# A state-space layer and a mixture of experts in one kernel: the first expert unit half a round earlier, 71 units instead of 72, one bias product, 14 of 16 token groups finished among the units

### What is the reference?

```python
# x: (32, 256, 128) float32, 8192 tokens of 128 features
def layer_1(x):                                  # recurrence over 256 time steps
    Bx = einsum('bsi,ni->bsn', x, B_w)
    state = tanh(exp(-min(A, 10)) * state + Bx[:, t])      # for t = 0 ... 255
    return einsum('bsn,on->bso', states, Wo) + bo

def layer_2(x):                                  # 8 experts, each token goes to its best 2
    logits = x_flat @ gate_w.T
    top_v, top_i = top_k(logits, 2); probs = softmax(top_v)
    for each expert e:                           # wg, wu: (512, 128), wd: (128, 512)
        hidden = silu(x_flat @ wg[e].T) * (x_flat @ wu[e].T)
        acc += weight[e][:, None] * (hidden @ wd[e].T)
    return acc

x = x + layernorm(layer_1(layernorm(x)))
x = x + layernorm(layer_2(layernorm(x)))
```

### What was edited?

Unit 0 now runs in the third and fourth quarter of round 8, so unit n runs in the half round before its old one, and 27 units instead of 26 lie in the rounds. For that, the first table is made in round 7 (its products between the rounds 7 and 8), and unit 0's first weight parts are made after step 4 of round 8. The 72nd unit is dropped, since 8 experts can fill at most 71 units; its spare result rows are set to zero by one transfer instead. The bias, before two one-row products that add its high and its low part, becomes one product with two rows. Groups 12 and 13 are finished during units 69 and 70 instead of behind the last one, and their power moves ahead of the gather of group 15; group 14's squares and statistics move into the last turns.

```diff
+    MU = MT - 1
-    R0, UPR = 9, 2
+    R0, UPR = 8, 2
+    AHEAD_OF = UPR * R0 + 1
-    SQUARES_AT = (50, 52, 54, 56, 58, 62, 67)
-    FINISH_AT = (58, 60, 62, 64, 66, 69)
+    SQUARES_AT = (50, 52, 54, 56, 58, 62, 65)
+    FINISH_AT = (57, 59, 61, 63, 65, 67, 69)
-    OUT_AT = (64, 66, 68, 70, 74, 77)
+    OUT_AT = (63, 65, 67, 69, 71, 73, 76)
-    POWERS = {9: (0, 1), 10: (2, 3), 11: (4,), 13: (5,), NG - 1: (6,)}
+    POWERS = {9: (0, 1), 10: (2, 3), 11: (4,), 13: (5,), 14: (6,)}
...
         def turn_of(c, q):
-            return UPR * (c - R0) + q // 2 if c >= R0 else None
+            n = UPR * c + q // 2 - AHEAD_OF
+            return n if n >= 0 else None
...
-        TURNS = MT + 2
-        FIRST_ALONE = UPR * (NG + LAST - R0)
+        TURNS = MU + 2
+        FIRST_ALONE = UPR * (NG + LAST) - AHEAD_OF
...
 # SyncE
-                    sp.dma_start(bo_row[:], bo.rearrange("(a d) -> a d", a=1)).then_inc(small_in, 16)
+                    sp.dma_start(bo_row[:], bo.rearrange("(a d) -> a d", a=1).broadcast_to([2, D])).then_inc(small_in, 16)
-            for n in range(MT):
+            for n in range(MU):
...
-            for n in range(MT, MT + XB):
+            for n in range(MU, MU + XB):
                 store_rows(n - XB)
+                if n == MU + XB - 1:
+                    sp.dma_start(y_sorted[ROWS - UR:ROWS, :].rearrange("(p a) d -> p (a d)", a=2), zero[:, 0:2 * D]
+                                 ).then_inc(y_st[MU % YB], 16)
 # GpSimd
-            powers(NG - 1)
 # TensorE
+                if table_at(c - 1) == 0:
+                    table_rows(0)
                 turn(turn_of(c, 0), 0)
                 if valid(c - 1):
                     pe.wait_ge(h_ok, TPT * GT * c)
                     wait_for(pe, x1_ok, GT * (c - 2))
-                    for h in range(2):
-                        pe.matmul(tiles4(ps, 3 - u), ones_r[:], bo_parts[:, h:h + 1, :].broadcast_to([1, GT, D]),
-                                  start=h == 0, stop=False)
+                    pe.matmul(tiles4(ps, 3 - u), ones_r[:], bo_parts[:].broadcast_to([2, GT, D]), start=True, stop=False)
...
-                    if c >= R0:
+                    if c > R0:
                         pe.wait_ge(xe_hi, turn_of(c, 0) + 2)
                         pe.wait_ge(xe_lo, turn_of(c, 0) + 2)
...
-                if table_at(c - 1) is not None and table_at(c - 1) < NF - 1:
+                if table_at(c - 1) is not None and 0 < table_at(c - 1) < NF - 1:
                     table_rows(table_at(c - 1))
 # ScalarE
                         if n == 0 and half == 0 and part == 0:
                             xe_high(0)
-                            part_high(0)
...
                 step(4)
+                if c == R0:
+                    part_high(0)
...
-            for n in range(FIRST_ALONE, MT):
+            for n in range(FIRST_ALONE, TURNS):
...
+                if n == MU - 1:
+                    squares(NG - 2)
-            for g in range(2 * len(SQUARES_AT), NG):
-                squares(g)
+            squares(NG - 1)
 # VectorE
                             xe_low(0)
-                            part_low(0)
...
-                if table_at(c - 1) is not None and table_at(c - 1) < NF - 1:
+                if table_at(c - 1) is not None and 0 < table_at(c - 1) < NF - 1:
                     table_holds(table_at(c - 1), STEPS_OF[table_at(c - 1)])
...
                 step(5)
+                if c == R0:
+                    part_low(0)
...
                 step(12)
                 add_x(2)
+                if table_at(c) == 0:
+                    table_holds(0, STEPS_OF[0])
...
                 step(15)
+                if table_at(c) == 0:
+                    table_made(0)
...
             for n in range(FIRST_ALONE, TURNS):
...
                 for b, at in enumerate(FINISH_AT):
                     if at <= n < at + GT // 2:
                         finish(b, (2 * (n - at), 2 * (n - at) + 1))
+                if n == MU:
+                    dve.wait_ge(mixed, NG - 1)
+                    spread_one(NG - 2)
-            dve.wait_ge(mixed, NG - 1)
-            spread_one(NG - 2)
-            finish(len(FINISH_AT))
             g = NG - 1
             dve.wait_ge(gath[g % 2], 16 * 2 * GT * (g // 2 + 1))
```

More of the change, by code:

```diff
@@ L86, in build @@
         assert FIRST[f + 1] <= 4 * COUNTED[f] - 7 and FIRST[f + 1] % PACK == 0
-        assert UPR * (COUNTED[f + 1] + 6 - R0) <= FIRST[f + 1]
+        assert UPR * (COUNTED[f + 1] + 6) - AHEAD_OF <= FIRST[f + 1]
     STARTED = (10, 12, 14, 15, NG)
@@ L113, in build @@
     assert all(m >= n + XB for m, n in zip(OUT_AT, FINISH_AT))
+    assert MU - 1 >= done_by(NG - 2)
     RW, PROB = D + 1, D
@@ L155, in build @@
         a_col = sb("a_col", [P, 1])
[L156 to L159, removed]
+        bo_sum = sb("bo_sum", [2, 1])
+        bo_row, bo_low = sb("bo_row", [2, D]), sb("bo_low", [2, D])
+        bo_high, bo_parts = sb("bo_high", [2, D], F32R), sb("bo_parts", [2, 1, D], F32R)
+        ones_r = sb("ones_r", [2, P], F32R)
         BwT, WoT = sb("BwT", [P, P]), sb("WoT", [P, P])
@@ L292, in unit_exists @@
         def unit_exists(n):
-            return not isinstance(n, int) or 0 <= n < MT
+            return not isinstance(n, int) or 0 <= n < MU
         def in_rounds(eng, body):
@@ L641, in _ @@
             pe.wait_ge(prep_c, 4)
-            pe.wait_ge(bo_ok, 6)
+            pe.wait_ge(bo_ok, 8)
             bx_group(0)
@@ L704, in unit_starts @@
                     t_x(0)
-                if n < MT and n % PACK == 0:
+                if n < MU and n % PACK == 0:
                     for j, e in enumerate(experts_of(pe, n // PACK)):
@@ L866, in _ @@
             pe.wait_ge(x1_ok, GT * NG)
-            for n in range(FIRST_ALONE, MT + 1):
+            for n in range(FIRST_ALONE, MU + 1):
                 alone(n)
@@ L1110, in _ @@
             dve.wait_ge(bo_ok, 3)
-            dve.tensor_copy(ones_r[:], ones_f[0:1, :]).then_inc(bo_ok, 1)
-            dve.tensor_copy(bo_parts[:, 0, :], bo_row[:]).then_inc(bo_ok, 1)
+            dve.tensor_copy(ones_r[:], ones_f[0:2, :]).then_inc(bo_ok, 1)
+            dve.tensor_copy(bo_high[:], bo_row[:]).then_inc(bo_ok, 1)
             dve.wait_ge(bo_ok, 5)
-            dve.tensor_tensor(bo_parts[:, 1, :], bo_row[:], bo_parts[:, 0, :].bitcast(F32),
-                              ALU.subtract).then_inc(bo_ok, 1)
+            dve.tensor_tensor(bo_low[:], bo_row[:], bo_high[:].bitcast(F32), ALU.subtract).then_inc(bo_ok, 1)
+            dve.wait_ge(bo_ok, 6)
+            dve.tensor_scalar(bo_low[:], bo_low[:], ident[0:2, 1:2], None, ALU.mult).then_inc(bo_ok, 1)
+            dve.wait_ge(bo_ok, 7)
+            dve.scalar_tensor_tensor(out=bo_parts[:, 0, :], in0=bo_high[:].bitcast(F32), scalar=ident[0:2, 0:1],
+                                     in1=bo_low[:], op0=ALU.mult, op1=ALU.add).then_inc(bo_ok, 1)
             ln1_bias(AHEAD - 1, 1)
@@ L1506, in finish, with spread_one, finish_one @@
                                                  in1=X[:, j, :], op0=ALU.mult, op1=ALU.add).then_inc(f_ok, 1)
+            def spread_one(g):
+                dve.bn_stats(fst[:, g, :], H[:, GT * g, :]).then_inc(f_st, 1)
+                dve.wait_ge(f_st, g + 1)
+                dve.bn_aggr(fmv[:, g, :], fst[:, g, :]).then_inc(f_mv, 1)
+                dve.wait_ge(f_mv, g + 1)
+                dve.tensor_scalar(fv[:, GT * g:GT * g + 1], fmv[:, g, 1:2], EPS, None, ALU.add).then_inc(f_ve, 1)
+                dve.wait_ge(f_sq, (GT - 1) * (g + 1))
+                dve.tensor_scalar(fv[:, GT * g + 1:GT * (g + 1)], sq[:, GT * g + 1:GT * (g + 1)], 1.0 / D, EPS,
+                                  ALU.mult, ALU.add).then_inc(f_ve, 1)
+            def finish_one(g):
+                dve.wait_ge(f_rs, NG // 2 + g - NG + 2)
+                for j in range(GT * g, GT * (g + 1)):
+                    dve.scalar_tensor_tensor(out=H[:, j, :], in0=H[:, j, :], scalar=fr[:, j:j + 1], in1=X[:, j, :],
+                                             op0=ALU.mult, op1=ALU.add).then_inc(f_ok, 1)
             for n in range(FIRST_ALONE, TURNS):
```

### Where does the old version spend its time?

One profiled execution on the slowest core, in us unless ns is written; L12 is line 12 of the kernel. 1 busy time (PEld: TensorE's weight loads), 2 busy tenths in 40 slices (PEclk: granted clock), 3 DMA queues, 4 the chain that ended last, 5 costly groups with the idle time before them and its releaser, 6 DMA issues.

```text
span 572.9 us, 14314 instructions
## 1 busy us (share of the span) xinstructions
PE 488.6 (85%) x3795; PEld 452.1 (79%) x3795; DVE 447.3 (78%) x1728; ACT 340.9 (60%) x1043; POOL 336.4 (59%) x342
## 2 busy tenths in 40 slices
PE   1478686749989899889999989999999999899992
PEld 1256464538878798779999989999999999899991
DVE  4688567767889789888988887777777787988885
ACT  2699877656667666666654344555455666555541
POOL 4233227773555655467767105777887747757762
PEclk9868789767989999899999999999999999999996
DMA  9605447556736554276778733333333323244334
GB/s 197 142 1 172 161 130 222 188 202 241 248 127 221 208 200 160 101 256 237 272 259 286 221 104 94 106 105 93 103 99 102 100 62 103 82 143 139 116 102 133
DMA packets 65600, 89.32 MB, mean 156 GB/s; under 512 B 8937, under 2 KB 39922, under 8 KB 65522
## 3 DMA queue, kind: packets, MB, share of 16 engines
q1 hardware_dynamic: 57330, 71.55, 39.3%
q0 software_dynamic: 8192, 16.86, 10.0%
HBM read 28.52 MB, written 59.85 MB: 154 GB/s over the span
## 4 chain that ended last, share of the span: by engine, by line
PE 54%; DVE 21%; ACT 9%; issue 7%; POOL 2%; DVEq 1%; DMA 1%; ACTq 1%; POOLq 0%; SPq 0%
PE ps L692 16%; PE ps L664 10%; PE ps L665 9%; PE ps L666 9%; DVE w_lo L1149 4%; DVE drive L1226 3%; DVE hidT L1125 2%; PE ps L653 2%; ACT w_hi L925 2%; PE ps L793 2%; ACT act_m L904 2%; ACT hid L932 2%; DVE st L1314 1%; POOL x_sorted L554 1%; PE ps L790 1%
## 5 line engine op out<-in xcount | busy, mean ns | idle before, releaser
L664 PE MATMUL ps<-xeT_hi,w_hi 128*128 128x256 f32 x576 | 180.1, 313 | 24.4 <-ACT act_m L904 11.8
L665 PE MATMUL ps<-xeT_lo,w_hi 128*128 128x256 f32 x576 | 165.0, 286 | 0.0
L666 PE MATMUL ps<-xeT_hi,w_lo 128*128 128x256 f32 x576 | 164.9, 286 | 0.0
L554 POOL DMA_INDIRECT x_sorted<-xr,pos x128 | 129.3, 1010 | 56.8 <-issue 34.0
L692 PE MATMUL ps<-Wd,hidT 128*128 x1152 | 153.4, 277 | 0.2
L692 PEld LDWEIGHTS ps<-Wd,hidT 128*128 128x128 f32 x1152 | 141.7, 193 | 1.2 <-issue 0.7
L664 PEld LDWEIGHTS ps<-xeT_hi,w_hi 128*128 128x128 f32 x576 | 111.5, 194 | 29.2 <-issue 20.8
L904 ACT ACTIVATE act_m<-ps 128x512 f32<-128x512 f32 x144 | 85.6, 595 | 77.2 <-PE ps L666 77.2
L1125 DVE TENSOR_TENSOR hidT<-act_m,ps 128x512 f32<-128x512 f32 x144 | 98.5, 684 | 39.1 <-ACT act_m L904 31.1
L1149 DVE TENSOR_TENSOR w_lo<-W,w_hi 128x512 fp32r<-128x512 f32 x144 | 107.5, 746 | 24.3 <-ACT w_hi L925 21.3
L665 PEld LDWEIGHTS ps<-xeT_lo,w_hi 128*128 128x128 f32 x576 | 111.7, 194 | 0.0
(11 more groups left out here) (163 smaller groups left out, 704.6 us busy)
## 6 DMA issues: line engine op xcount, KB each, us to landing
y_sorted<-zero SPq DMA_DIRECT2D x64, 512.0 KB, 4.5
stage_in<-x_sorted SPq DMA_DIRECT2D x72, 129.0 KB, 2.4
y_sorted<-y_out SPq DMA_DIRECT2D x72, 128.0 KB
X<-in_L_attn_x_dram SPq DMA_DIRECT2D x16, 256.0 KB, 7.3
out_dram<-H SPq DMA_DIRECT2D x32, 128.0 KB
stage_in<-in_L_ffn_wg_dram SPq DMA_DIRECT2D x8, 256.0 KB, 4.5
stage_in<-in_L_ffn_wu_dram SPq DMA_DIRECT2D x8, 256.0 KB, 3.3
stage_in<-in_L_ffn_wd_dram SPq DMA_DIRECT2D x8, 256.0 KB, 3.1
```

The source lines that it names most:

```text
L554: pool.indirect_dma_start(out=x_sorted, out_offset=bass.IndirectOffsetOnAxis(ap=pos[:, w, GT * g + k:GT * g + k + 1], axis=0), in_=xr[:, g ...
L664: pe.matmul(acc, hi, xeT_hi[:, m // 2 % 2, :], start=True, stop=False)
L665: pe.matmul(acc, hi, xeT_lo[:, m // 2 % 2, :], start=False, stop=False)
L666: last = pe.matmul(acc, lo, xeT_hi[:, m // 2 % 2, :], start=False, stop=True)
```

### How long did it take before?

| what | value |
|---|---|
| median of 3 executions | 576.03 us (574.71 to 576.1) |
| the profiled execution: own time, span of its trace | 575.24 us, 572.9 us |
| busy over the span | PE 85%, DVE 78%, ACT 60%, POOL 59% |
| chain that ended last, by engine | PE 54%, DVE 21%, ACT 9% |
| the same chain, the two bias products (L790) | 1% |
| 116.60 to 134.30 us | PE busy 9.74 of 17.70 us, granted clock 0.60 |
| 134.30 to 151.10 us | PE busy 15.84 of 16.80 us, granted clock 0.91 |
| 334.00 to 430.00 us (units alone) | PE busy 93.86 of 96.00 us, clock 1.00 |
| 430.00 to 557.00 us (units alone) | PE busy 122.74 of 127.00 us, POOL 87.89, clock 1.00 |
| 557.00 to 572.90 us (end) | PE busy 4.50 of 15.90 us, DVE 8.10, POOL 5.20 |

### What was predicted before the run?

Bounds: the recurrence's chain with woven units, the units alone (TensorE busy nearly throughout), and a serial tail behind group 15's gather. 4.65 + 4.0 + 1.5 - 3 = 7.1 us, from 576.0 to about 569.0 us, between 565.0 and 573.0.

### Faster or slower?

Slower: a run takes 0.95% more time than it did.

The changed kernel takes 579.79 us in the median of 11 runs (578.38 to 583.63), the kernel before 574.99 us beside it (572.52 to 576.1). The ratio is 1.0095, with a 95% interval of 1.007 to 1.012: about 1% slower, where 7 us less were forecast. The profiled execution took 580.51 us; its span is 578.4 us, 5.5 us longer than the span before. Ratios here are worked out from fast runs alone; three of the 31 runs of the kernel before that stand beside the first four experiments were slow and are left out of them.

What follows compares the result with a forecast made beforehand.

Steps and rivals of the forecast that it cites:

- the one on the units: Units alone: two 4.65 us turns leave, but only the one moved into round 8 brings group 15's gather forward.
- 3 us for round 8: Round 8: unit 0's start-up falls there, its rows hardly earlier; the recurrence comes out 3 us later (2 to 5).
- lost slack: Round 8: late unit 0 rows stall engines over 10 us; later half rounds lose slack against tables; about 579 us.
- 4.0 us of the tail: Tail: without last unit and finishing of groups 12 and 13, VectorE's sum starts near 560.7 instead of 564.75 us.
- The moved power: Ahead of group 15's gather: the power, about 1.7 us, fits into the 2.23 us of waiting for a store.
- the whole 4.65 us of that next step: First step of round 9: it waited 4.65 us for unit 0 to start up, a start now falling into round 8.
- The bias product: Recurrence's chain: with its twin 1% of the span, half of it in rounds with units; dropping one returns some 1.5 us.

Runs made afterwards that it cites:

- the first four experiments: Changed kernel, clearing one unit later: 574.63 us; kernel before, clearing one unit earlier: 581.26; changed kernel, finishing later: 577.24; changed kernel, unit 0 back in round 9: 576.49.

### Why was the prediction wrong?

The forecast was 569 us, 7 us faster; the kernel became about 5 us slower. The step that failed is the one on the units: starting unit 0 half a round earlier was to bring the gather of group 15 forward by the 4.65 us of one unit, less 3 us for round 8. That gather started 9.6 us later instead. Ahead of it lay two losses that the prediction put at nothing, because it let the rest of the schedule shift along unharmed: a wait in SyncE's list and the moved finishing.

- **The main cause: a wait in SyncE's list.** The clearing of the rows behind each expert's last row must wait for the last scatters and stands at the load of unit 28. The change moved the units half a round ahead of the scatters and left it there. SyncE waited 8.3 us instead of 2.8, the store of unit 23 went out 12.4 us after its data were ready, and with two output buffers VectorE stood 6.6 us and TensorE 5.1 us. With nothing but the clearing one unit later (packed into three units instead of four), the changed kernel took 574.63 us instead of 579.79. With nothing but the clearing one unit earlier, the kernel before took 581.26 us instead of 575.93. The prediction named lost slack only as a remote risk, and looked for it at the tables. The 2.8 us that SyncE already waited in the kernel before was the sign.

- **The second cause: finishing moved in front of the last gather.** The prediction counted 4.0 us of the tail as pure gain, with the last unit and the finishing of groups 12 and 13 out of VectorE's way. The tail did lose 4.1 us. But the finishing went one unit earlier, partly in front of unit 67, whose store starts the gather of group 15. By VectorE's output copies the ten units from 57 to 67 took 56.60 us instead of 52.97. Of these 3.6 us, 2.2 are TensorE's (55.70 us instead of 53.49 between the down products of the two units), which stood 5.2 us instead of 3.4 for the parts of the weights. The other 1.4 are the copy of unit 67 itself, which came right behind four finishing operations that took 2.17 us. With the finishing put back to its old units and groups 12 and 13 behind the last unit, these units took 53.62 us in the changed kernel, the tail stayed 20 us long, and the time fell to 577.24 us. So the shorter tail did not need groups 12 and 13 out of it: the dropped unit, and the power and statistics moved ahead of the gather, are left to explain it, and no run parts these. Behind the last unit VectorE idled for 4.34 us in the changed kernel; the work had been free there.

- **The moved power: free only in the slower kernel.** It was expected to fit into the 2.23 us that the last gather waited. In the changed kernel it did. With the finishing put back, the gather started 5.4 us behind the copy of unit 67 instead of 3.7, right behind a power of 2.13 us. By that difference the power costs up to 1.7 us there; no run moved it back.

- **Round 8: the size at the upper side.** 3 us (2 to 5) were expected for starting unit 0 in round 8. The half round grew by 7.2 us and the next step gave back 3.1: 4.1 us; in the three other profiled kernels with this start it was 4.5 to 5.4 us by the same steps. The prediction told the whole 4.65 us of that next step as waiting for unit 0; 1.51 us of it stayed. Against the 4.65 us of a unit alone that it saves, that leaves almost nothing. Without the other two losses, starting unit 0 in round 8 gave 571.24 us and in round 9 571.99, with overlapping intervals, and the copy of unit 30 came 1.38 and 1.41 us earlier than in the kernel before.

- **The bias product: too large, as far as can be seen.** 1.5 us were expected, and no run isolates it. The lag against the kernel before fell only from 5.6 us in round 9 to 4.8 in round 20, by GpSimd's timeline, and with unit 0 back in round 9 it was 1.8 us in round 9 and 2.0 at the first gather. Between the starts of rounds 10 and 15 the six profiled kernels with one product won 0.3 to 1.5 us on the kernel before; the one that had two, the kernel before with its clearing moved, lost 0.35. One product of two rows takes as long as each of the two before, 497 against 494 ns in the median; only half of them are left.

- **The sum by the traces.** The changed kernel's lag behind the kernel before is 4.8 us at the end of the rounds, of which 1.5 us lay there before round 8; at step 8 of round 7 the other profiled kernels lie between 0.4 us ahead and 1.1 us behind. The wait adds 5.4 us at the first gather (10.2 - 4.8). The unit out of the stage alone takes off 4.9: the copy of unit 30 came 5.3 us later than before. Slower units bring unit 67 to 10.0 us and the last gather to 9.6 us, and the tail takes off 4.1: 5.5 us, the difference of the spans.

With both causes out, and the change otherwise whole, the kernel took 571.24 us, 0.9922 of the kernel before (0.99 to 0.9944): 4.5 us less, where 7 were forecast. That gain is the tail's: the last gather started at 549.59 us, 0.85 us later than in the kernel before, and 19.9 us were left behind it instead of 24.2. What the earlier unit and the bias product were to add did not come. That the two causes make the slower time is shown by these runs. How the slower units divide further is open: between the two copies lie 41 finishing operations instead of 37, and they took 14.4 us instead of 11.2, with some stretching beside GpSimd, told below, while the low parts of the weights took 15.2 us instead of 16.3.

### What carries over to other kernels?

When work is moved earlier, list every wait that is tied to its index, on the engine that issues transfers too. Ask what each waits for, and whether that has moved along: a wait that was nearly over becomes a stop for everything queued behind it. Before pulling work out of a tail, look whether an engine idles there anyway. Work that was free behind the last unit can cost time ahead of the event that starts the tail, even if the engine that does it is not the busiest one there: here 3.0 us in ten units (56.60 against 53.62 us).

### What did the runs show of the hardware?

A VectorE operation with both operands in SBUF stretched beside GpSimd's sums of 128x512 values. In the changed kernel's timeline the same subtraction takes 0.68 us and, beside such a sum, 2.09; four finishing operations take 2.17 us beside another sum where 1.13 is usual:

```profile
493.63 0.68 DVE L1161 TENSOR_TENSOR w_lo<-W,w_hi 128x512 fp32r<-128x512 f32 x1
...
498.68 2.09 DVE L1161 TENSOR_TENSOR w_lo<-W,w_hi 128x512 fp32r<-128x512 f32 x1
498.93 1.27 POOL L599 TENSOR_TENSOR H<-H,tmp 128x512 f32<-128x512 f32 x1
...
552.48 1.28 POOL L599 TENSOR_TENSOR H<-H,tmp 128x512 f32<-128x512 f32 x1 [1.60 <-DMA tmp<-y_sorted,pos]
...
552.52 2.17 DVE L1522 SCALAR_TENSOR_TENSOR H<-H,fr,X 128x128 f32<-128x128 f32 x4
```

Beside GpSimd's powers of 128x8 values the subtraction kept 0.68 to 0.69 us. The product of units, with one operand in PSUM, keeps its 0.68 us mean in the same stretch (683 ns over 20 of them). The Trainium skill, page "SBUF — State Buffer", section "Who interferes with whom", says that a VectorE instruction with two SBUF inputs contends with a GpSimd instruction that reads SBUF, while one with at most one SBUF input, outside the 2-port perf modes, does not. This trace agrees for the sums, with 2.09 against 0.68 us. Both kernels have such collisions (a subtraction of 1.94 us before); how much of the difference between the two they make is open.

A store issued right behind two large zero fills freed its buffer 5.9 us later (issued at 328.93 us, the waiting copy began at 334.80), with the DMA engines 83% busy in that stretch; the median landing of these stores is 2.1 us.
